# A recurrence kernel: counted threshold register, seeds in two parts, output transposes behind two steps, whole-array products

## What was changed

TensorE's threshold for the states, a register sum `turn + s` at each wait, becomes a register of its own that is raised by one after each step. Each parity is seeded in two parts: slots 0 to 6 near the end of the turn ahead (after steps 12 and 13), slot 7 inside the turn (after steps 2 and 3); TensorE's waits for the seeds move behind other steps. The two output transposes stand behind steps 7 and 8, one each, with a filler of 64 columns for the first. The linear product goes from steps 5 and 6 to steps 2 to 5, the input product from 9 and 10 to 9 to 12, each piece as one matmul over the whole array instead of four on tiles. The fillers behind steps 13 and 14 shrink to 256 columns. VectorE takes x at the head of its turn. In the prologue the energy matmuls and their evacuation stand ahead of the transposes of x.

```diff
--- before.py
+++ after.py
@@ -22,11 +22,17 @@
 
 FILL = 512
 
+SEED_FILL = 256
+
 
 X_TRANSPOSE = 0
-LINEAR = (5, 6)
-OUT_TRANSPOSE = 7
-INPUT = (9, 10)
+LINEAR = (2, 3, 4, 5)
+OUT_TRANSPOSE = (7, 8)
+INPUT = (9, 10, 11, 12)
+
+
+LATE = 2
+SEED_LATE = (3, 4)
 
 LOAD_AT = 2
 STORE_AT = 10
@@ -39,8 +45,9 @@
     N = B * L
     SLOTS = L // 2
     assert HALVES == 2 and D == HALVES * P and T == BLOCKS * L and BLOCKS >= 4 and N <= P
-    assert X_TRANSPOSE < LOAD_AT < LINEAR[0] and LINEAR[-1] < OUT_TRANSPOSE < HL < INPUT[0] and INPUT[-1] < L - 2
-    assert OUT_TRANSPOSE < STORE_AT
+    EARLY = SLOTS - LATE // 2
+    assert X_TRANSPOSE < LOAD_AT <= LINEAR[0] and LINEAR[-1] < OUT_TRANSPOSE[0] and INPUT[-1] < L - 3
+    assert OUT_TRANSPOSE[-1] <= HL < INPUT[0] and OUT_TRANSPOSE[-1] < STORE_AT
 
     ctx = ExitStack()
     with ctx:
@@ -121,6 +128,7 @@
         z_ready = [sem("z0_ready"), sem("z1_ready")]
         h_ready = [sem("h0_ready"), sem("h1_ready")]
         z_seeded = [sem("z_even_seeded"), sem("z_odd_seeded")]
+        z_last_seeded = [sem("z_even_last_seeded"), sem("z_odd_last_seeded")]
         x_loaded = sem("x_loaded")
         xs_ready = sem("xs_ready")
         x_t_ready = sem("x_t_ready")
@@ -214,11 +222,9 @@
                                                x_rows[:, slot, half * P:(half + 1) * P], ident[0:N, 0:N])
                 last.then_inc(x_transposed, 1)
 
-            def transpose_out():
-                for half in range(HALVES):
-                    last = nc.tensor.transpose(out_ps[:, half * P:(half + 1) * P],
-                                               sum_t[:, half].rearrange("p b t -> p (b t)"), ident[:])
-                last.then_inc(out_transposed, 1)
+            def transpose_out(half):
+                return nc.tensor.transpose(out_ps[:, half * P:(half + 1) * P],
+                                           sum_t[:, half].rearrange("p b t -> p (b t)"), ident[:])
 
             def by_tiles(dst, weights, half, moving, **flags):
                 for q in range(QUADS):
@@ -231,6 +237,11 @@
                 flags = flags or dict(start=(k == 0), stop=(k == HALVES - 1))
                 return by_tiles(dst[:, half * N:(half + 1) * N], weights[:, k], half,
                                 tokens[:, k].rearrange("p b t -> p (b t)"), **flags)
+
+            def whole_array_piece(dst, weights, tokens, half, k):
+                return nc.tensor.matmul(dst[:, half * N:(half + 1) * N], weights[:, k, half * P:(half + 1) * P],
+                                        tokens[:, k].rearrange("p b t -> p (b t)"),
+                                        start=(k == 0), stop=(k == HALVES - 1))
 
             PIECES = [(half, k) for half in range(HALVES) for k in range(HALVES)]
 
@@ -249,8 +260,6 @@
                                            ident[0:B, 0:B])
             last.then_inc(cond_transposed, 1)
             stream_zeros(512)
-            pe.wait_ge(x_first_loaded, DMA)
-            transpose_x(1)
             pe.wait_ge(ys_sq_ready, 1)
             pe.wait_ge(w0_sq_ready, HALVES)
             for half in range(HALVES):
@@ -258,6 +267,8 @@
                     last = by_tiles(energy_ps[:, half * B:(half + 1) * B], w0_sq[:, k], half, ys_sq[:, k],
                                     start=(k == 0), stop=(k == HALVES - 1))
             last.then_inc(energy_summed, 1)
+            pe.wait_ge(x_first_loaded, DMA)
+            transpose_x(1)
             pe.wait_ge(w0_loaded, DMA)
             pe.wait_ge(xs_ready, L)
             for half, k in PIECES:
@@ -285,56 +296,70 @@
             ORDERS = ([(0, 0), (0, 1), (1, 0), (1, 1)], [(0, 0), (1, 0), (0, 1), (1, 1)])
 
 
-            def recurrence(turn, s):
+
+            h_due = pe.alloc_register("h_due")
+            pe.reg_mov(h_due, 1)
+
+            def recurrence(s):
                 before = B * ((s - 1) % L)
                 at = B * (s // 2)
                 waited = set()
                 for k, half in ORDERS[s % 2]:
                     if k not in waited:
-                        pe.wait_ge(h_ready[k], turn + s if s else turn)
+                        pe.wait_ge(h_ready[k], h_due)
                         waited.add(k)
                     last = by_tiles(z_columns(s % 2, half, at, at + B), wh_sb[:, k], half,
                                     h_t[:, k, before:before + B], start=False, stop=True, skip_group_check=True)
                     if k == HALVES - 1:
                         last.then_inc(z_ready[half], 1)
+                pe.reg_add(h_due, h_due, 1)
+
+            pe.wait_ge(z_seeded[0], 1)
 
             with turns(pe, 1, L) as turn:
                 for s in range(L):
-
-                    if s < 2:
-                        pe.wait_ge(z_seeded[s], turn)
-                    recurrence(turn, s)
+                    recurrence(s)
 
                     if s == X_TRANSPOSE:
+
+                        pe.wait_ge(z_seeded[1], turn)
                         pe.wait_ge(x_loaded, turn + (DMA - 1))
                         stream_zeros(HALVES * N)
                         transpose_x(0)
                     elif s in LINEAR:
-                        half = LINEAR.index(s)
-                        if half == 0:
+                        if s == LINEAR[0]:
                             pe.wait_ge(xs_ready, turn + (2 * L - 1))
                             pe.wait_ge(x_t_ready, turn + (2 * L - 1))
-                        for k in range(HALVES):
-                            last = piece_of_product(lin_ps, w0_sb, xs_t, half, k)
-                        if half == HALVES - 1:
+                        if s in SEED_LATE:
+                            pe.wait_ge(z_last_seeded[(s - 1) % 2], turn + (L - 1))
+                        last = whole_array_piece(lin_ps, w0_sb, xs_t, *PIECES[LINEAR.index(s)])
+                        if s == LINEAR[-1]:
                             last.then_inc(lin_summed, 1)
                     elif s in INPUT:
-                        half = INPUT.index(s)
+                        if s == INPUT[0]:
+                            pe.wait_ge(x2_ready, turn + (2 * L - 1))
+                        last = whole_array_piece(input_ps, wx_sb, x2_next, *PIECES[INPUT.index(s)])
+                        if s == INPUT[-1]:
+                            last.then_inc(input_summed, 1)
+                    elif s in OUT_TRANSPOSE:
+                        half = OUT_TRANSPOSE.index(s)
                         if half == 0:
-                            pe.wait_ge(x2_ready, turn + (2 * L - 1))
-                        for k in range(HALVES):
-                            last = piece_of_product(input_ps, wx_sb, x2_next, half, k)
+                            pe.wait_ge(sum_ready, turn + (HL - 1))
+                            stream_zeros(N)
+                        last = transpose_out(half)
                         if half == HALVES - 1:
-                            last.then_inc(input_summed, 1)
-                    elif s == OUT_TRANSPOSE:
-                        pe.wait_ge(sum_ready, turn + (HL - 1))
-                        stream_zeros(HALVES * N)
-                        transpose_out()
+                            last.then_inc(out_transposed, 1)
+                    elif s in (L - 3, L - 2):
+
+                        pe.wait_ge(z_seeded[(s - 1) % 2], turn + L)
+                        stream_zeros(SEED_FILL)
                     else:
                         stream_zeros(FILL)
 
             pe.wait_ge(sum_ready, HL * (2 * BLOCKS + 1))
-            transpose_out()
+            for half in range(HALVES):
+                last = transpose_out(half)
+            last.then_inc(out_transposed, 1)
 
         @block_ctx.vector
         def _(dve):
@@ -369,13 +394,14 @@
                     last = nc.vector.tensor_tensor(sum_t[:, half, :, lo:hi], x2_now[:, half, :, lo:hi], h, ALU.add)
                 last.then_inc(sum_ready, HL)
 
-            def seed(parity, count):
-                src = input_ps[:, 0:HALVES * N].rearrange("p (h b u v) -> p v h u b", h=HALVES, b=B, v=2)[:, parity]
+            def seed(parity, lo, hi):
+                src = input_ps[:, 0:HALVES * N].rearrange("p (h b u v) -> p v h u b", h=HALVES, b=B, v=2)
                 banks = z_all[:, parity * HALVES * BANK:(parity + 1) * HALVES * BANK]
                 dst = banks.rearrange("p (h c) -> p h c", h=HALVES)[:, :, 0:SLOTS * B]\
                     .rearrange("p h (u b) -> p h u b", b=B)
-                every = bias_t[:].rearrange("p (h u b) -> p h u b", u=1, b=1).broadcast_to([P, HALVES, SLOTS, B])
-                nc.vector.tensor_tensor(dst, src, every, ALU.add).then_inc(z_seeded[parity], count)
+                every = bias_t[:].rearrange("p (h u b) -> p h u b", u=1, b=1)\
+                    .broadcast_to([P, HALVES, hi - lo, B])
+                return nc.vector.tensor_tensor(dst[:, :, lo:hi], src[:, parity, :, lo:hi], every, ALU.add)
 
             def copy_out(n):
                 dve.wait_ge(out_transposed, n)
@@ -396,10 +422,10 @@
```

(23 more changed lines are left out.)

## What the kernel has to compute

```python
# x (4, 512, 256), cond (4, 256), w0, Wx, Wh (256, 256), b (256,)
def cond_linear(x, y, w):
    ys = y / sqrt(256)
    d = rsqrt(einsum('bi,io->bo', ys * ys, w * w) + 1e-8)
    return einsum('bsi,io->bso', x * ys[:, None, :], w) * d[:, None, :]

def rnn(x, h0, Wx, Wh, b):
    xp = einsum('ntd,dh->nth', x, Wx) + b
    h[t] = tanh(xp[:, t] + h[t-1] @ Wh)      # 512 steps, one after the other
    return h

x = x + cond_linear(x, cond, w0)
out = x + rnn(x, cond, Wx, Wh, b)
```

## Baseline

| | before |
|---|---|
| median of 3 runs | 371.53 us (370.78 to 372.49) |
| the profiled execution | 371.14 us, span 369.3 us |
| PE busy | 354.0 us (96%) |
| ACT busy (tanh) | 155.3 us (42%), 174 ns for one tanh |
| DVE busy | 96.4 us (26%), 232 ns for one seed |
| recurrence matmuls, z_all | 16384 records, 241.0 us |
| fillers, idle_ps | 389 records, 139.8 us |
| linear and input products | 1056 and 1024 records, 28.7 and 26.7 us |
| transposes of the output, of x | 66 and 66 records, 290 and 256 ns for one |
| granted TensorE clock, mean | 0.997 |
| chain that ended last | PE 94%, issue 2%, DMA 1%, DVE 1% |

### Its profile

The page is one execution under the profiler, slowest core; times in us unless marked ns, Lnnn a source line. Parts: engine busy times, 40 slices in busy tenths (PEclk is TensorE's granted clock), DMA queues, the critical chain, the costliest instruction groups (busy, mean ns, idle before and its releaser), DMA issues.

```text
span 369.3 us, 41741 instructions
## 1 busy us (share of the span) xinstructions
PE 354.0 (96%) x19103; PEld 237.9 (64%) x19103; DVE 96.4 (26%) x434; ACT 155.3 (42%) x1027; POOL 2.7 (1%) x12
## 2 busy tenths in 40 slices
PE   6989999999999999999999999999999999999995
PEld 4667666666666666666666666666666666666663
DVE  2302312322331331232232223223223312312321
ACT  2223444444444444444444444444444444444442
POOL 2000000000000000000000000000000000000000
PEclk9999999999999999999999999999999999999998
DMA  3000000000000000000000000000000000000000
GB/s 102 11 4 8 15 14 9 12 14 14 7 14 14 8 13 14 13 8 14 14 7 14 14 8 14 14 12 9 14 14 7 14 14 8 14 14 14 7 7 14
DMA packets 5523, 5.16 MB, mean 14 GB/s; under 512 B 584, under 2 KB 5516, under 8 KB 5516
## 3 DMA queue, kind: packets, MB, share of 16 engines
q1 hardware_dynamic: 4700, 4.27, 4.0%
q10 hardware_dynamic: 816, 0.79, 0.6%
HBM read 2.95 MB, written 2.10 MB: 14 GB/s over the span
## 4 chain that ended last, share of the span: by engine, by line
PE 94%; issue 2%; DMA 1%; DVE 1%; POOLq 0%; ACT 0%; SPq 0%; DVEq 0%
PE z_all L226 59%; PE idle_ps L207 20%; PE lin_ps L226 5%; PE input_ps L226 5%; PE rows_ps L219 3%; PE rows_ps L213 3%; DMA x_rows<-in_x_dram 1%; POOLq L46 0%; ACT h_t L466 0%; DVE out_rows L382 0%; SPq L158 0%; DVE sum_t L369 0%; DVE z_all L378 0%; DVE xs_t L352 0%; DVE lin_t L407 0%
## 5 line engine op out<-in xcount | busy, mean ns | idle before, releaser
L226 PEld LDWEIGHTS z_all<-h_t,wh_sb 128*32 128x32 f32 x16384 | 197.1, 112 | 117.4 <-ACT h_t L466 88.7
L226 PE MATMUL z_all<-h_t,wh_sb 128*32 128x4 f32 x16384 | 241.0, 178 | 7.9 <-issue 2.4
L466 ACT ACTIVATE h_t<-z_all 128x4 f32<-128x4 f32 x1024 | 153.4, 174 | 207.2 <-PE z_all L226 206.7
L207 PE MATMUL idle_ps<-zeros 128*32 128x512 bf16 (+1 forms) x389 | 139.8, 360 | 0.0
L378 DVE TENSOR_TENSOR z_all<-input_ps,bias_t 128x64 f32<-128x64 f32 x66 | 15.2, 232 | 140.6 <-ACT h_t L466 139.4
L207 PEld LDWEIGHTS idle_ps<-zeros 128*32 128x32 bf16 x389 | 39.4, 101 | 0.0
L357 DVE TENSOR_TENSOR lin_t<-lin_ps,demod 128x128 f32<-128x128 f32 x32 | 9.3, 291 | 107.4 <-PE lin_ps L226 107.4
L226 PE MATMUL lin_ps<-xs_t,w_sb 128*32 128x64 f32 x1056 | 28.7, 228 | 0.0
L226 PE MATMUL input_ps<-x_next,wx_sb 128*32 128x64 f32 x1024 | 26.7, 223 | 0.0
L369 DVE TENSOR_TENSOR sum_t<-x_now,h_t 128x32 f32<-128x32 f32 x130 | 21.3, 203 | 5.2 <-issue 5.1
L226 PEld LDWEIGHTS lin_ps<-xs_t,w_sb 128*32 128x32 f32 x1056 | 19.8, 114 | 0.1
(11 more groups left out here) (34 smaller groups left out, 12.6 us busy)
## 6 DMA issues: line engine op xcount, KB each, us to landing
x_rows<-in_x_dram SPq DMA_DIRECT2D x33, 64.0 KB
out_dram<-out_rows SPq DMA_DIRECT2D x32, 64.0 KB
w_sb<-in_L_cond_weight_dram ACTq DMA_DIRECT2D x1, 256.0 KB, 2.9
wx_sb<-in_L_cond_Wx_dram ACTq DMA_DIRECT2D x1, 256.0 KB, 3.1
wh_sb<-in_L_cond_Wh_dram ACTq DMA_DIRECT2D x1, 256.0 KB, 3.0
cond_rows<-in_cond_dram SPq DMA_DIRECT2D x1, 4.0 KB
bias_t<-in_L_cond_b_dram SPq DMA_DIRECT2D x1, 1.0 KB, 3.3
```

Source lines behind the costliest of these rows:

```text
L207: nc.tensor.matmul(idle_ps[0:Q, 0:n], zeros[:, 0:Q], zeros[:, 0:n], start=True, stop=True, tile_position=(0, 0))
L226: last = nc.tensor.matmul(dst[Q * q:Q * (q + 1), :], weights[:, at:at + Q], moving, tile_position=(0, Q * q), **flags)
L466: nc.scalar.activation(h_t[:, half, B * s:B * (s + 1)], z_columns(s % 2, half, at, at + B), ACT.Tanh).then_inc(h_ready[half], 1)
```

## Timing with the edit

New time over old: 1.436, so slower.

The changed kernel takes 533.57 us (median of 4 runs, 532.69 to 534.04) against 371.17 us (median of 4 runs) for the kernel before: a ratio of 1.436, 95% interval 1.432 to 1.441. It is 162 us slower, although it has fewer instructions (38,607 records against 41,741). Ratios here leave out executions more than 1.5% above the fastest of the same kernel, and medians keep all.

A forecast was written before the change was run, and what follows sets the result against it. The prediction took a chain of 512 dependent steps, not TensorE's work, as the bound. Terms: 4.2 (transposes) + 1.5 (loop's end) + 0.4 (start) + 0.2 (tail) - 1.0 (late seed) = 5.3 us, so 366.2 us, range 362.0 to 370.5.

The forecast's parts named there:

- The bound: In the steady part, a chain of 512 dependent steps (matmuls, tanh, matmuls) sets the time, not TensorE's work.
- Whole-array pieces cost nothing: In the linear and input products, whole-array pieces replace sixteen records by two and stay off the chain: nothing.
- A slow clock as the way to slower: TensorE's fast clock comes some turns later, about 2.7 us each, or is lost at times: 374 us; slower overall 0.08.
- a way to faster: In the first two turns, fewer instructions could shorten TensorE's gaps for issue, one of 1.00 us; no gain given.
- The output transposes behind two steps: Splitting both transposes from one step over two, with shorter fillers, wins 0.13 of 0.16 us, 32 times: 4.2 us.
- The loop's end: At the step crossing it, earlier seeds and the counted register remove wait instructions: 0.05 us in 31 turns, 1.5 us.
- The prologue: At the start, with the energy first, the last input product can begin 0.4 us sooner.
- the late seed: Between steps 3 and 4 it comes close to VectorE's deadline: 0.03 us a turn, 1 us back.

## Review

### Why the prediction was wrong

**The main cause.** TensorE ran at its slow clock for all but the start, because what the change gave it to do no longer brought the fast clock back. In the changed kernel the granted clock fell from 1.00 to 0.50 (2.4 to 1.2 GHz) just before 13 us and stayed there to the end of the 530.9 us span; the kernel before was slow through its first 31 us and fast from about 32 us on. The time went from 371.17 to 533.57 us. The early fall alone is not the cause: with the products and fillers as before and the rest of the change left in, the clock fell at 12 us too, came back for good between 39 and 40 us, and the kernel took 371.13 us. Two parts of the change kept the clock down, and runs show each:

- *Fewer and shorter fillers.* The product pieces, spread over eight steps, and the second output transpose took the place of five full fillers, and two more were halved: of ten streams of 512 zero columns in a turn three were left. The kernel before with only its fillers cut in this way took 449.1 us instead of 372.5, clock 0.50. The other way round, the changed kernel with tile pieces took 432.25 us at the slow clock, and 371.15 us at the fast one once fillers stood behind the pieces again. 432.25 - 371.15 = 61 us are the price of the slow clock with the tile form.
- *The whole-array form.* With the pieces on tiles the changed kernel took 432.25 us, with whole-array pieces 533.57: the other 101 us. At the slow clock a step with such a piece takes 1.16 us (13.84 to 15.00 us of the changed kernel's trace); with a tile piece the steps took 0.69 and 0.79 us by turns, 0.74 on average. (1.16 - 0.74) x 8 steps x 32 turns = 108 us, an estimate. The form also works against the clock: in the kernel before it alone, with all full fillers kept, made it come at 212 us instead of 32 (459.72 us, one execution), and in the changed kernel a full filler behind each whole-array piece did not bring it back (630.07 us, one execution).

What it is in this work that keeps the clock down stays open; no run separates it.

The form's rows, first of the kernel before, then of the changed kernel (line, engine, operation, xcount, busy us, mean ns):

```profile
L226 PEld LDWEIGHTS lin_ps<-xs_t,w_sb 128*32 128x32 f32 x1056 | 19.8, 114 | 0.1
```

```profile
L242 PE MATMUL lin_ps<-xs_t,w_sb 128*128 128x64 f32 x256 | 87.8, 447 | 0.0
L242 PEld LDWEIGHTS lin_ps<-xs_t,w_sb 128*128 128x128 f32 x256 | 63.9, 311 | 2.2
```

The time from the start of a whole-array piece to the start of the next recurrence is, in the changed kernel's trace, 0.62 us at the slow clock (14.38 to 15.00) and 0.37 at the fast one (12.40 to 12.77). The recurrence before it holds 0.54 and 0.36, so at the fast clock too such a step comes to 0.73 us, where an undisturbed one takes 0.63 to 0.70. A piece has two weight loads of 128 columns at 311 ns each on average; a tile piece has eight of 32 columns, which run side by side. Whether the loads, the matmuls or the change from the whole array back to tiles holds the time is not shown: the two loads overlap, and no run takes them apart. The Trainium skill, "TensorE: Matmul & The Clock Gate", section "LDWEIGHTS (loading the stationary operand)", says that the time of a load goes with its columns and not with its rows; the trace agrees in direction, 311 ns for 128 columns against 151 for 32 in the changed kernel, both with 128 rows, so it says nothing of the rows.

**Point by point.**

- *The bound.* The kernel is bound by a chain of 512 dependent steps "and not by TensorE's work". Right for the kernel before, where TensorE waited 88.7 us for tanh before its weight loads. In the changed kernel it no longer holds for the steps with a piece: that wait is 34.5 us in all and TensorE is busy 99% of the span. The fillers looked like free idle work, and the sum of the prediction has no term for taking them away. With the products on tiles and the fillers there the fast clock came and stayed, and without the fillers it did not.
- *Whole-array pieces cost nothing because two records replace sixteen.* "Stay off the chain: nothing" failed: they cost 101 us at the slow clock. The count of records said nothing; even at the fast clock the kernel before with whole-array pieces has a turn of 12.06 us against 10.85.
- *A slow clock as the way to slower, 374 us, chance 8%.* This is the step that missed most. The mechanism was named, with lighter pieces as its reason, and its size missed by a factor of 50: 374 us is 3 more than before, and it became 162 more. It was priced as some turns at 2.7 us each, for a state expected to pass, and it did not pass. A lasting slow clock could have been priced from the same trace, since the steps of the first turns took 0.83 us with a filler and the later ones 0.67: an estimate of 0.16 x 512 = 82 us. That is near what cutting the fillers alone cost, 77 us. The prediction also named a way to faster here, that fewer instructions shorten the gaps for issue in the first turns. They did go away with the whole-array pieces (TensorE was busy 1.00 us of each us from 13 to 40 us), but next to 162 us this was worth little.
- *The output transposes behind two steps, 4.2 us.* Right: with the products left as before, that step fell from 0.79 to 0.66 us and the one behind it stayed at 0.67, 0.13 x 32 = 4.2.
- *The loop's end, 1.5 us back.* Wrong in sign. That step rose from 0.73 to 0.79 us, the one after it from 0.70 to 0.74, and the third fell from 0.63 to 0.60: 0.07 x 32 = 2.2 us lost. (The undisturbed step of 0.63 us that the loss was measured against runs from 189.73 to 190.36 us; its matmuls began at 189.67, and it took 0.70. But every second undisturbed step does take 0.63, as the one from 191.79 to 192.42 us.) The chain there runs through the odd seed (0.23 us), then a filler of 0.38 us that waited for it behind step 14: the wait was moved from ahead of a step to ahead of a filler, and filler and issue now come late. That the moved waits are the cause is read from the chain; no run moved them alone.
- *The prologue, 0.4 us; the late seed, 1.0 us lost.* The last input product began at 7.96 us instead of 8.47, but the first recurrence only at 9.83 instead of 10.00. The late seeds cost nothing that shows: with the products as before the steps around them took 0.69, 0.63 and 0.70 us.
- Together, with the products and fillers as before, these parts took the turn from 10.85 to 10.84 us and the time to 0.996 (0.993 to 0.999) of the kernel before, about 1.5 us; 5.3 us had been forecast, 1.4%.

**How the clock fell.** The Trainium skill, "TensorE: Matmul & The Clock Gate", Part 1, says that the throttled state is the default and that activity releases it; the trace agrees, as a filler of 512 columns took 0.61 us at 2.58 us and 0.38 at 10.92. The table of the two states in the same part of the Trainium skill has the slow state come after an idle stretch. Here it came without one: the longest gap of TensorE since 7 us was 0.42 us, ahead of 9.83, from 12 to 14 us TensorE was busy 2.00 of 2.00 us, and the clock fell from 1.00 to 0.50. The measurement decides: a TensorE that the records show busy can lose its clock, and at 99% busy it can stay without it.

### What to carry to other kernels

Work that only fills waiting time may be what brings TensorE's fast clock and holds it: before replacing it by shorter work, price the kernel with every step at its slow-clock duration, which the first turns of the trace showed here, and keep a filler behind what replaces it (that was enough for tile pieces, 371.15 us, and not for whole-array ones, 630.07). Don't price a matmul by its records: on this chain of dependent steps one whole-array float32 piece with 64 columns cost more than four tile matmuls side by side, 101 us for 256 pieces at the slow clock. And a wait moved off a step onto the filler ahead of it can still delay the next step.

### What the runs showed of the hardware that was not expected

- The clock fell in a stretch in which TensorE was busy 1.00 us of each us, and stayed at 0.50 for 518 us at 99% busy.
- Such an early fall need not last: in the kernel with the products and fillers as before it came at 12 us, and the clock was back for good between 39 and 40 us.
- More work can be faster: with fillers added behind the tile pieces the time fell from 432.25 to 371.15 us.
- The fast clock can come very late in a program whose turns are all alike: at 212 us in the kernel before with whole-array pieces, a turn taking 16.83 us ahead of it and 12.06 after. What set off the rise there stays open.
- The granted clock in the records read 1.00 all through the kernel with whole-array pieces and full fillers, while its fillers took 0.6 us; the duration of a known matmul is the surer sign.
- When the clock rises varies between executions: the changed kernel with tile pieces and fillers ran from 368.0 to 381.1 us with mean granted clocks from 0.999 to 0.905. These means are of the records, which can read too high.
